# Gated recurrence: two candidate products moved behind the low reset products

### What does this kernel compute?

```python
def step(h, x_t):
    fused = sigmoid(concatenate([x_t, h], axis=-1) @ w_W + w_b)
    hidden_state, output_state = split(fused, 2, axis=-1)
    memory_state = x_t @ wx_W + wx_b + hidden_state * (h @ wh_W + wh_b)
    h_new = output_state * h + (1.0 - output_state) * tanh(memory_state)
    return (h_new, h_new)
```

### What was edited?

The two products of the high weights with highs for the first candidate tile (o = 0, kc = 0 and 1) no longer stand ahead of the wait for lows; they stand behind the low reset products, beside those of the second tile. The number of products is the same.

```diff
                     hidden_products(1, high)
-                    hidden_products(0, high, [0])
                     pe.wait_ge(low_ready, t + (s + 1))
                     state_products(R, 0, low).then_inc(reset_summed, 1)
-                    hidden_products(0, high, [1])
+                    hidden_products(0, high)
                     hidden_products(0, low).then_inc(memory_operands, 1)
                     state_products(Z, 1, high)
                     state_products(Z, 0, high)
```

### What did one profiled run look like?

The page is one execution under the profiler, slowest core; times in us unless marked ns, Lnnn a source line. Parts: engine busy times, 40 slices in busy tenths (PEclk is TensorE's granted clock), DMA queues, the critical chain, the costliest instruction groups (busy, mean ns, idle before and its releaser), DMA issues.

```text
span 865.9 us, 56876 instructions
## 1 busy us (share of the span) xinstructions
PE 851.1 (98%) x24293; PEld 717.3 (83%) x24293; DVE 543.4 (63%) x2714; ACT 391.0 (45%) x1677; POOL 6.1 (1%) x19
## 2 busy tenths in 40 slices
PE   7999999999999999999999999999999999999998
PEld 5888888888888888888888888888888888888887
DVE  6666666666666666666666666666666666666665
ACT  3444444444444444444444444444444444444444
POOL 2000000000000000000000000000000000000000
PEclk9999999999999999999999999999999999999999
DMA  2000000000000000000000000000000000000000
GB/s 96 10 6 12 12 12 12 0 12 12 12 12 5 7 12 12 12 12 0 12 12 12 12 0 12 12 12 12 12 0 12 12 12 12 0 12 12 12 6 6
DMA packets 10232, 10.29 MB, mean 12 GB/s; under 512 B 1264, under 2 KB 9712, under 8 KB 10224
## 3 DMA queue, kind: packets, MB, share of 16 engines
q1 hardware_dynamic: 9936, 10.10, 3.7%
q10 hardware_dynamic: 288, 0.07, 0.0%
HBM read 5.97 MB, written 4.19 MB: 12 GB/s over the span
## 4 chain that ended last, share of the span: by engine, by line
PE 84%; DVE 8%; ACT 6%; issue 2%; DMA 1%; ACTq 0%
PE bank_r L551 25%; PE bank_c L558 15%; PE banks_mz L551 13%; PE banks_mz L484 11%; PE banks_mz L446 10%; PE bank_r L484 6%; DVE highs L397 4%; DVE banks_mz L392 4%; PE bank_c L484 3%; ACT reset_row L311 3%; ACT banks_mz L316 3%; DMA h_sb<-h 1%; PE banks_mz L502 0%; DVE tops L342 0%; ACTq L260 0%
## 5 line engine op out<-in xcount | busy, mean ns | idle before, releaser
L275 ACT ACTIVATE carry<-carry,unit 128x16 f32<-128x16 f32 x513 | 163.1, 318 | 206.2 <-DVE carry L399 199.6
L551 PEld LDWEIGHTS bank_r<-highs,ws 128*128 128x128 f16 x4096 | 136.2, 96 | 137.9 <-DVE highs L397 137.8
L558 PE MATMUL bank_c<-highs,ws 128*128 128x8 f16 x4096 | 231.5, 169 | 0.0
L392 DVE TENSOR_TENSOR_SCAN banks_mz<-reset_row,bank_c 128x32 f32<-128x32 f32 x512 | 116.8, 228 | 168.7 <-ACT reset_row L311 168.7
L397 DVE TENSOR_TENSOR_SCAN highs<-banks_mz,carry 128x48 f16<-128x48 f32 x512 | 131.1, 256 | 127.0 <-ACT banks_mz L316 127.0
L446 PE MATMUL banks_mz<-ws 128*128 128x256 f16 x512 | 199.0, 389 | 0.0
L551 PE MATMUL bank_r<-highs,ws 128*128 128x32 f16 x4096 | 188.8, 181 | 7.3
L551 PE MATMUL banks_mz<-highs,ws 128*128 128x16 f16 x4096 | 179.9, 176 | 0.0
L558 PEld LDWEIGHTS bank_c<-highs,ws 128*128 128x128 f16 x4096 | 174.5, 96 | 0.1
L316 ACT ACTIVATE banks_mz<-banks_mz 128x32 f32<-128x32 f32 x512 | 93.2, 182 | 150.6 <-DVE banks_mz L392 150.6
L311 ACT ACTIVATE reset_row<-bank_r 128x16 f32<-128x16 f32 x512 | 95.0, 185 | 107.2 <-PE bank_r L551 107.2
(11 more groups left out here) (78 smaller groups left out, 1260.5 us busy)
## 6 DMA issues: line engine op xcount, KB each, us to landing
X<-x SPq DMA_DIRECT2D x33, 128.0 KB, 2.0
y<-X SPq DMA_DIRECT2D x32, 128.0 KB, 1.7
ws<-w_state SPq DMA_DIRECT2D x2, 384.0 KB, 3.8
wi<-w_input SPq DMA_DIRECT2D x2, 384.0 KB, 5.2
bias<-bias ACTq DMA_DIRECT2D x1, 64.0 KB, 3.6
h_sb<-h ACTq DMA_DIRECT2D x1, 8.0 KB, 4.4
```

Of the source, the lines that this page charges most:

```text
L275: return nc.scalar.activation(turned_state(q), state(q), ACT.Identity, scale=-1.0, bias=state_unit)
L392: nc.vector.tensor_tensor_scan(memory(par, sg), reset_row[:, :], memory_sums(par, sg), 0.0, ALU.mult, ALU.add).then_inc(gate_operands, 1)
L551: last = nc.tensor.matmul(to, weights(ws, part, kc, gate, o), moving, start=False, stop=True, skip_group_check=True)
L558: last = nc.tensor.matmul(hidden_sums(par, sg, o), weights(ws, part, kc, C, o), half_columns(half, q, kc), start=False, stop=True, skip_gr ...
```

### What were the times without the change?

| What | Value |
|---|---|
| Time, median of 3 runs | 867.86 us (867.58 to 868.17) |
| Profiled execution, own time | 867.7 us |
| Its span | 865.9 us |
| Granted TensorE clock, mean | 1.0 of full |
| PE busy | 851.1 us (98%) |
| PE weight loads busy | 717.3 us (83%) |
| DVE busy | 543.4 us (63%) |
| ACT busy | 391.0 us (45%) |

### Did it help?

New time over old: 1.0133, so slower.

The changed kernel takes 879.35 us (median, 879.11 to 879.89), the kernel before 868.01 us in the same comparison (867.58 to 868.27). The ratio is 1.0133 (95% interval 1.0121 to 1.0145). That is 11.3 us more, or 11.3 / 512 = 0.022 us a step. The span grew by as much, from 865.9 to 877.2 us, and the granted clock is 1.0 of full in both.

A forecast was written before the change was run, and what follows sets the result against it. The prediction took each step as one dependent chain, with spare time in PE. The update gate's products, two slots later, would delay its sigmoid 0.01 to 0.02 us a step, 5 to 10 us over 512 steps: 874 us, range 866.5 to 880.

The forecast's parts named there:

- The low reset products are pinned by their data: On PE, the low reset products wait for lows, not the queue; with twelve products ahead they start where they do now.
- The prediction's rival: The queue holds the low reset products; they start up to 0.05 us earlier, candidate caps gain, 860 us; chance of faster 0.11.
- Two slots are 0.05 us: On PE, 18 products lie between 401.02 and 401.48, so a slot is 0.0256 us and two are 0.05 us.
- The candidate stays ahead of the scan: The candidate's last product ends near 401.47, with hand-over 401.51, still ahead of the scan's start at 401.53.
- The gate's sigmoid becomes late, by 0.01 to 0.02 us a step, 874 us: Update gate products end at 401.77, so the sigmoid on ACT starts at 401.81, 0.02 us late; 5 to 10 us over 512 steps.

### Why the time rose, and what the prediction had right and wrong

**The main cause.** TensorE runs each step's products in order and waits in the middle for lows, the low part of the state. The change takes two candidate products out of the stretch ahead of that wait, which they only filled, and puts them behind it, ahead of the update gate's products, which have no room for both. The gate's last product comes two slots, 0.05 us, later after the reset products of lows. It had 0.03 us of slack by the rows before the sigmoid on ScalarE that reads it together with the scan's result; the step grew by the rest, 0.022 us, and 512 steps give 11.3 us (879.35 us against 868.01 us). Averaged over the steps of the traces the last gate product ends 0.048 us later after the step's first reset product, which puts the slack at 0.048 - 0.022 = 0.026 us, one slot and hardly more. The sigmoid's idle time rose from 150.6 to 162.4 us, and what ends it is now the gate's product on TensorE in place of the scan on VectorE. Two runs single it out. The kernel before with two unread products added ahead of the gate, and nothing else changed, took 880.19 us, while TensorE still idled 126.2 us for the high part of the state, so it was the place of the two products and not the amount of work. The changed kernel with two gate products put into the freed place, and the candidate left late, took 867.85 us.

**"The low reset products are pinned by their data": right to 0.01 us.** The prediction read this from two equal gaps of 0.06 us between an operand and its first product. With fourteen, twelve and ten products ahead of the wait, the first reset product of lows starts 0.36 us after the first of highs every time, so the freed slots are idle. Averaged over the steps it is 0.365 us with fourteen and 0.357 us with twelve or ten: the queue did hold it before, but by 0.008 us, of which 0.002 us reach the last low product. The prediction's rival, in which the queue held these products by up to 0.05 us and the time would fall to 860 us, is out. Its price was also wrongly worked out. Had the queue held them, the last candidate and the last gate product would have kept their places in it and ended as before, at 401.42 and 401.72. With the hand-over of 0.04 us that allows the scan to start 0.07 us earlier and the sigmoid behind it 0.03 us (401.76 against 401.79). So the gate and not the candidate would have capped the gain, at 0.03 us a step or 15 us, and not at 0.015 us a step.

**"Two slots are 0.05 us": right.** With two further candidate products moved behind the low reset products, the time rose by another 26.1 us over 512 steps, 0.0255 us for each product. The Trainium skill, page "TensorE: Matmul & The Clock Gate", section "Wait — 56ns, not 53.3ns?", states that matmuls never start less than about 25 ns apart however few columns they have. The trace agrees: in the changed kernel 20 products of 8 to 16 columns, each with its own weight load, take from 400.99 to 401.50, 0.0255 us each.

**"The candidate stays ahead of the scan": right, and by little.** After the change its products end at 401.44 (401.20 + 0.24) and the scan starts at 401.50, released by the reset sigmoid; with the hand-over of 0.04 us that is 0.02 us to spare. With two more products ahead of it the scan waited for the candidate.

**"The gate's sigmoid becomes late, by 0.01 to 0.02 us a step, 874 us": right in mechanism and direction, too small in size.** The measured time lies in the range of 866.5 to 880 us but at its upper end; the rise forecast was 6 us and the measured one 11.3 us. The term that was mis-sized is this one. By the rows the gate is ready at 401.81 against a start at 401.79, 0.02 us late, and the measured value is 0.022 us; the prediction took 0.01 to 0.02 us, and its 874 us amounts to 0.012 us a step. The only reason it gives is that rows are rounded to 0.01 us, which can move the term up as well as down. Without that discount, two slots of 0.051 us less the slack of 401.79 - (401.72 + 0.04) = 0.03 us are 0.021 us a step, 10.8 us, which gives 878.7 us. That this comes so near is partly luck, as each of these rows could be off by half of 0.01 us, which is 2.6 us in 512 steps. That there is a slack of more than one slot and less than two was then shown directly: with only one of the two products moved the kernel took 868.12 us (ratio 1.0003, 0.9994 to 1.0013), and with two more than the change moves it took 905.45 us.

**What stays open.** The two unread products cost 12.4 us where the change cost 11.3 us. The reset sigmoid idles 107.2 us in that kernel and 106.0 us in the changed one, but the count of products ahead of the wait doesn't explain it: with two gate products in the freed place, fourteen ahead again, it idles 105.9 us. The cause of this 1 us isn't known.

### What carries over to other kernels?

Work that fills a wait on one engine is free up to the length of the wait. In this kernel taking it out gave nothing back that could be measured, and what it then stood ahead of paid; so ask where the moved work lands. List every operand that joins at a dependent instruction with its own slack (here the reset sigmoid and the candidate at the scan, the scan and the gate at the sigmoid behind it), since the one that isn't named as releaser today may be 0.03 us behind, and in a loop of 512 steps a slot of 0.0255 us is 13 us. Which products fill the wait made no difference here: two gate products gave 867.85 us and two candidate products 867.79 us. Either choice leaves the same number of products between the wait and the gate's last one, which had the least room.

### What did the runs show that was not expected?

The page's chain of what ended last is a poor guide in this kernel. It read PE 84% before and PE 98% after, which looks like the change; but with one product moved it also reads PE 98%, at an unchanged 868.12 us. These are its shares before, after and with one product moved:

```profile
PE 84%; DVE 8%; ACT 6%; issue 2%; DMA 1%; ACTq 0%
PE 98%; DVE 1%; issue 1%; DMA 0%; ACTq 0%; ACT 0%; DVEq 0%
PE 98%; DMA 1%; issue 1%; SPq 0%; DVE 0%; ACT 0%; ACTq 0%
```

With one product moved the gate's last product ends 0.004 us before the scan, averaged over the steps, which may be why; that was not tested. The idle time and the releaser of the joining instruction (L316: 151.7 us, still the scan) told the changed kernel from it.

The loss has a sharp threshold. One product moved back costs nothing that could be measured, two cost 11.3 us, four cost 905.45 - 867.79 = 37.7 us. After the slack is used up, each slot is paid for in full.

The hand-over from a TensorE product's end, as the profile draws it, to the ScalarE instruction that waits for it is 0.04 us in these traces (401.74 to 401.78 in the changed kernel), and from the scan on VectorE to the same instruction 0.03 us (401.76 to 401.79 in the kernel before). The Trainium skill, page "Perfetto Trace Analysis", section "Per-instruction lifecycle: what the profiler-reported window actually captures", says that the spreading of a semaphore lies outside the windows that a profile draws. The trace agrees with such a gap between the rows, and it has to be added to the producer's end on each side before slacks are compared.
